# A transformer layer's second half put into one block, with the down weights spilled to HBM and read back

### What does this kernel compute?

```python
x = x + 0.5 * ffn(layernorm(x))        # x is 2 x 1024 x 512
x = x + attention(layernorm(x), Wq, Wk, Wv, Wo)   # 32 query heads, 8 key heads, width 16, causal
x = x + 0.5 * ffn(layernorm(x))        # the same weights a second time

def ffn(x):                            # hidden width 1376, each weight W + b a of rank 16
    return matmul_lora(silu(matmul_lora(x, gate)) * matmul_lora(x, up), down)
```

### What was edited?

`attention`, `output_projection` and `ffn` become one block, `attention_to_end`, with one program for each engine. Wo is loaded and transposed inside attention, at pair 3. The output projection is cut in 16 pieces (four of the contraction for each group), each with its own loads of context and reciprocals: the four pieces of group 0 are multiplied between the score fills of the last pair, those of group 1 and 2 after it, and those of group 3 between the transposes of the second feed-forward's first group. SBUF room for this comes from the down weights: their high and low parts are stored to HBM during the first feed-forward and loaded again, in four steps, once all output rows are stored. In the first layer the statistics of a group follow its residuals in the same step of VectorE's order instead of the next one, and Wq is loaded when merging is through, apart from Wk and Wv, which still wait for the second group's transposes. The diff is cut to its core; the body of the second feed-forward is unchanged.

```diff
...
+        w = {**w, "downH": place("downH", [P, FC, E], F32R, 0), "downL": place("downL", [P, FC, E], F32R, DOWN)}
...
             sp.wait_ge(merge.job_low, len(merge.jobs))
+            heads.load_query_weights(sp, Wq)
             sp.wait_ge(norm.xT_ps, 2 * TILES)
-            heads.load_weights(sp, Wq, Wk, Wv)
+            heads.load_key_weights(sp, Wk, Wv)
             for t in range(1, NGROUP + 1):
                 store(t - 1)
+                if t == 2:
+                    for to, whole in zip(down_spill, down_w):
+                        sp.dma_start(to[:, 0:FC - 1, :], whole[:, 0:FC - 1, :].bitcast(F32)).then_inc(spilled, 16)
+                        sp.dma_start(to[0:FH[-1], FC - 1, :], whole[0:FH[-1], FC - 1, :].bitcast(F32)
+                                     ).then_inc(spilled, 16)
...
                 if t and at == 3:
                     for j in range(TILES):
                         residual(t - 1, j)
-                if t and at == 4:
                     for j in range(TILES):
                         norm1.bn_stats(dve, t - 1, j, (y_done, TILES * (t - 1) + j + 1))
                     norm1.aggregate(dve, t - 1)
...
-def ffn(nc, sem, psum, ident, w, src, dst, name):
...
+def attention_to_end(nc, sem, psum, ident32, w, room, q_parts, k_parts, values, context, recips, Wo, x1, x2, dst,
+                     down_spill):
...
+            def load_piece(n):
+                t, c = divmod(n, CC)
+                b, half = divmod(t, HALVES)
+                columns, heads = slice(GROUP * half, GROUP * half + GROUP), slice(b * HKV + 2 * c, b * HKV + 2 * c + 2)
+                if n >= CRING:
+                    wait_piece(sp, n - CRING)
+                sp.dma_start(c_ring[:, n % CRING, :], context[heads, :, columns].rearrange("g r t -> (g r) t")
+                             ).then_inc(c_in[n % CRING], 16)
+                if n >= RRING:
+                    sp.wait_ge(scaled, n - RRING + 1)
+                sp.dma_start(r_ring[:, n % RRING, :],
+                             recips[heads, :, columns].rearrange("g h t -> (g h) t").unsqueeze(1).broadcast_to(
+                                 [2 * HPG, DH, GROUP])).then_inc(r_in[n % RRING], 16)
+
+            def load_o_res(t):
+                if t:
+                    sp.wait_ge(o_stored, 16 * TILES * t)
+                else:
+                    sp.wait_ge(wo_ps, CC)
+                sp.dma_start(o_res[:], x1[t].rearrange("(j p) d -> p j d", p=P)).then_inc(o_res_in, 16)
+
+            def store_o(t):
+                for j in range(TILES):
+                    sp.wait_ge(o_done, TILES * t + j + 1)
+                    sp.dma_start(x2[t, P * j:P * j + P, :], o_res[:, j, :]).then_inc(o_stored, 16)
+
+            def load_x(t):
+                if t:
+                    sp.wait_ge(norm.xT_ps, TILES * t)
+                else:
+                    sp.wait_ge(probs_free, PROBS + NU * NKV)
+                    sp.wait_ge(o_stored, 16 * TILES)
+                sp.dma_start(x[:], x2[t].rearrange("(j p) d -> p j d", p=P)).then_inc(x_in, 16)
...
+                if g == 1:
+                    sp.dma_start(wo_nat[:], Wo.rearrange("(c p) d -> p c d", p=P)).then_inc(wo_in, 16)
+                if g == NKV - 3:
+                    sp.wait_ge(ctx_stored, 16 * STORES * HKV)
+                    sp.wait_ge(rd_stored, DMA + 16 * HKV)
+                    load_o_res(0)
+                    for n in range(RRING):
+                        load_piece(n)
+                if g == NKV - 1:
+                    for n in range(RRING, 2 * CC):
+                        load_piece(n)
             store(NKV - 1)
+            store_o(0)
+            load_x(0)
+            load_o_res(1)
+            sp.wait_ge(ctx_stored, 16 * STORES * (NKV - 2))
+            sp.wait_ge(rd_stored, DMA + 16 * (NKV - 2))
+            load_piece(8)
+            load_piece(9)
             store_recip(NKV - 1)
+            load_piece(10)
             sp.wait_ge(ctx_stored, 16 * STORES * NKV)
             sp.wait_ge(rd_stored, DMA + 16 * NKV)
+            load_piece(11)
+            load_piece(12)
+            load_piece(13)
+            store_o(1)
+            load_o_res(2)
+            load_piece(14)
+            load_piece(15)
+            load_res(0)
+            store_o(2)
+            load_o_res(3)
+            load_x(1)
+            store_o(3)
+            sp.wait_ge(o_stored, 16 * TILES * NGROUP)
+            for piece, (c0, c1) in enumerate(down_pieces):
+                for to, spilled in zip(down_w, down_spill):
+                    whole = min(c1, FC - 1)
+                    sp.dma_start(to[:, c0:whole, :].bitcast(F32), spilled[:, c0:whole, :]).then_inc(down_in[piece], 16)
...
+            for t in range(1, NGROUP):
+                store_y(t - 1)
+                load_res(t)
+                if t + 1 < NGROUP:
+                    load_x(t + 1)
+            store_y(NGROUP - 1)
...
+            def project(t, c):
+
+                n = CC * t + c
+                pe.wait_ge(c_low, n + 1)
+                for j in range(TILES):
+                    if c == 0 and t == 0:
+                        pe.wait_ge(sm_free, SRING + sm_index(NKV - 1, NS - 1) + 1)
+                    elif c == 0 and t == 1:
+                        pe.wait_ge(st_free, RING + st_index(NKV - 1, NF - 1) + 1)
+                        pe.wait_ge(ctx_free, 1 + 2 * NKV)
+                    elif c == 0:
+                        pe.wait_ge(o_done, j + 1)
+                    last = o_products(pe, t, c, (j,))
+                    if c == CC - 1:
+                        last.then_inc(o_ps, 1)
+                if c < CC - 1:
+                    last.then_inc(piece_ps, 1)
...
+                if g == WO_AT:
+                    for n in range(CC):
+                        turn_wo(n)
                 for what, a, b in order:
                     if what == "scores":
                         scores(g, a)
+                        if g == NKV - 1 and a in (8, 15, 22, 29):
+                            project(0, (8, 15, 22, 29).index(a))
...
+            for t in (1, 2):
+                for c in range(CC):
+                    project(t, c)
+
+            def transpose(t, j):
+
+                pe.wait_ge(norm.low_done, TILES * t + j - 1) if TILES * t + j >= 2 else pe.wait_ge(o_done, 7 + j)
+                norm.transpose(pe, t, j, XT + j % 2)
+
+            for c in range(CC):
+                pe.wait_ge(c_low, 3 * CC + c + 1)
+                for j in (0, 1):
+                    if c == 0:
+                        pe.wait_ge(o_done, TILES + j + 1)
+                    last = o_products(pe, 3, c, (j,))
+                    if c == CC - 1:
+                        last.then_inc(o_ps, 1)
...
+                transpose(0, c)
...
+                        if g == NKV - 2 and a in (30, 32, 34, 36):
+                            piece_high((a - 30) // 2)
+                        if g == NKV - 1 and a in (16, 26):
+                            piece_high(CC + (a - 16) // 10)
...
+            for n in range(CC + 2, PIECES):
+                piece_high(n)
...
+            def piece_scale(n):
+                dve.wait_ge(c_in[n % CRING], 16 * (n // CRING + 1))
+                dve.wait_ge(r_in[n % RRING], 16 * (n // RRING + 1))
+                nc.vector.tensor_tensor(c_ring[:, n % CRING, :], c_ring[:, n % CRING, :], r_ring[:, n % RRING, :],
+                                        ALU.mult).then_inc(scaled, 1)
+
+            def piece_low(n):
+                dve.wait_ge(c_high, n + 1)
+                nc.vector.tensor_tensor(c_cut[:, n % CRING, :], c_ring[:, n % CRING, :],
+                                        c_top[:, n % CRING, :].bitcast(F32), ALU.subtract).then_inc(c_low, 1)
+
+            def piece(n):
+                piece_scale(n)
+                piece_low(n)
+
+            def o_residual(t, j):
+                dve.wait_ge(o_ps, TILES * t + j + 1)
+                dve.wait_ge(o_res_in, 16 * t + 16)
+                nc.vector.tensor_tensor(o_res[:, j, :], psum[:, o_bank(t, j), :], o_res[:, j, :],
+                                        ALU.add).then_inc(o_done, 1)
...
+                if g == NKV - 2:
+                    for n in range(CC):
+                        piece_scale(n)
+                    for n in range(CC):
+                        piece_low(n)
...
+            for j in range(TILES):
+                o_residual(0, j)
+            piece(6)
+            piece(7)
             recip(NKV - 1)
...
-def output_projection(nc, sem, psum, ident, Wo, context, recips, src, dst):
...
+            piece(8)
+            piece(9)
+            for j in range(TILES):
+                norm.bn_stats(dve, 0, j, (x_in, 16))
+            norm.aggregate(dve, 0)
+            for j in range(TILES):
+                o_residual(1, j)
+            piece(10)
+            for j in range(TILES):
+                norm.scale(dve, 0, j)
+            for n in range(11, PIECES):
+                piece(n)
+            for j in range(TILES):
```

(174 more changed lines are left out.)

426 lines of the change are left out of this document (122 added, 304 removed).

### What did one profiled run look like?

One profiled execution on the slowest core, in us unless ns is written; L12 is line 12 of the kernel. 1 busy time (PEld: TensorE's weight loads), 2 busy tenths in 40 slices (PEclk: granted clock), 3 DMA queues, 4 the chain that ended last, 5 costly groups with the idle time before them and its releaser, 6 DMA issues. The chain is left out here.

```text
span 1524.3 us, 19531 instructions
## 1 busy us (share of the span) xinstructions
PE 1383.1 (91%) x7017; PEld 886.6 (58%) x7017; DVE 758.0 (50%) x1951; ACT 530.8 (35%) x1003; POOL 277.6 (18%) x305
## 2 busy tenths in 40 slices
PE   4999999999999738999999999983749999999999
PEld 3787788788787512333333333322537878788787
DVE  5433443443441568888888888812342222232212
ACT  3222221121121103777777777781111111111111
POOL 1111141141151310121221211210001111111111
PEclk9999999999999856999999999996879999999999
DMA  5121131021021162233242242208830020020100
GB/s 188 56 71 42 42 87 42 28 68 61 28 64 37 43 99 29 37 53 56 38 70 40 45 64 38 45 10 190 212 130 28 0 84 0 1 83 1 55 1 28
DMA packets 93904, 87.42 MB, mean 57 GB/s; under 512 B 50304, under 2 KB 58496, under 8 KB 93808
## 3 DMA queue, kind: packets, MB, share of 16 engines
q1 hardware_dynamic: 90368, 85.82, 23.2%
q10 hardware_dynamic: 3440, 0.36, 0.2%
HBM read 59.67 MB, written 25.95 MB: 56 GB/s over the span
## 5 line engine op out<-in xcount | busy, mean ns | idle before, releaser
L1499 ACT ACTIVATE probs<-psum 128x512 f32<-128x512 f32 (+1 forms) x608 | 310.0, 580 | 105.6 <-PE psum L1435 99.6
L1420 PE MATMUL psum<-k_stack,q_stack 96*128 96x512 bf16 (+3 forms) x768 | 236.1, 348 | 34.0 <-DMA k_stack<-k_parts 24.4
L1525 DVE CUSTOM_DVE_ANT_0 masked_scores<-psum,mask 128x128 bf16<-128x128 f32 (+3 forms) x512 | 232.5, 484 | 43.8 <-PE psum L1420 39.4
L1435 PE MATMUL psum<-q_stack,k_stack 98*128 98x512 bf16 (+1 forms) x608 | 217.7, 374 | 6.9 <-ACT probs L1499 3.6
L1522 DVE TENSOR_REDUCE rowmax<-psum 128x1 f32<-128x512 f32 x256 | 175.9, 687 | 10.1 <-PE psum L1420 8.8
L1420 PEld LDWEIGHTS psum<-k_stack,q_stack 96*128 96x128 bf16 x768 | 73.0, 99 | 168.8 <-DVE rowmax L1525 84.5
L1451 PE MATMUL psum<-probs,v_ones 128*32 128x512 f32 (+3 forms) x1536 | 163.5, 498 | 0.6 <-POOL probs L1407 0.3
L1407 POOL TENSOR_SCALAR_AFFINE_SELECT probs<-probs 128x512 f32<-128x512 f32 x128 | 81.5, 637 | 398.7 <-ACT probs L1499 398.7
L1197 DVE SCALAR_TENSOR_TENSOR ffn_hid<-ffn_hid,psum 128x512 f32<-128x512 f32 (+1 forms) x44 | 30.2, 686 | 193.0 <-ACT ffn_hid L1159 193.0
L1435 PEld LDWEIGHTS psum<-q_stack,k_stack 98*128 98x128 bf16 x608 | 58.5, 98 | 107.1 <-ACT probs L1499 77.6
L1091 POOL TENSOR_TENSOR ffn_hidL<-ffn_hid,ffn_hidH 128x512 fp32r<-128x512 f32 (+1 forms) x44 | 57.0, 1296 | 319.3 <-ACT ffn_hidH L1165 319.3
(11 more groups left out here) (147 smaller groups left out, 2552.9 us busy)
## 6 DMA issues: line engine op xcount, KB each, us to landing
q_stack<-q_parts SPq DMA_DIRECT2D x96, 128.0 KB, 4.3
q_parts<-parts SPq DMA_DIRECT2D x48, 128.0 KB, 1.8
ffn_x<-L_attn_x SPq DMA_DIRECT2D x4, 1024.0 KB, 5.9
ffn_res<-L_attn_x SPq DMA_DIRECT2D x4, 1024.0 KB, 7.3
x<-ffn_res SPq DMA_DIRECT2D x16, 256.0 KB, 2.0
context<-ctx_out SPq DMA_DIRECT2D x64, 64.0 KB, 2.2
ctx_sb<-context SPq DMA_DIRECT2D x4, 1024.0 KB, 7.3
recip_sb<-recips SPq DMA_DIRECT2D x32, 128.0 KB, 9.0
```

The source lines that it names most:

```text
L1420: nc.tensor.matmul(psum[:, SM + n % SRING, 0:keys], q[0:SROWS, slot, hh, P * qt:P * qt + P], k[0:SROWS, slot, k0:k0 + keys], start=True, s ...
L1435: nc.tensor.matmul(st_tile(g, n), k[0:MROWS, slot, P * kt:P * kt + P], q[0:MROWS, slot, hh:hh + heads, q0:q0 + w], start=True, stop=True). ...
L1499: nc.scalar.activation(probs[:, u % PROBS, hh:hh + heads, 0:units[u][2]], st_tile(g, a), ACT.Exp, scale=DH ** -0.5).then_inc(st_free, 1)
L1525: nc.vector.tensor_tensor_reduce(out=unused[:, n % SRING, 0:keys], in0=scores, in1=mask[:, BANK - keys:BANK], scale=1.0, scalar=NEG, op0=A ...
```

### What were the times without the change?

| | us |
|---|---|
| median of three runs | 1525.04 |
| lowest, highest | 1522.52, 1530.24 |
| the profiled execution, its time | 1526.26 |
| its span in the trace | 1524.3 |
| PE busy | 1383.1 (91%) |
| DVE busy | 758.0 (50%) |
| ACT busy | 530.8 (35%) |
| POOL busy | 277.6 (18%) |
| mean granted TensorE clock | 0.951 of full speed |

### Did it help?

Faster: a run takes 3.3% less time than it did.

| | us |
|---|---|
| after, median of 4 runs (lowest, highest) | 1474.59 (1473.46, 1475.09) |
| before, median of 4 runs beside them | 1524.11 |
| ratio after to before, 95% interval | 0.9667, 0.9639 to 0.9695 |
| span of the profiled execution after | 1473.1 |

The page after: busy time of each engine, and TensorE's row of the 40 slices (36.8 us each).

What follows compares the result with a forecast made beforehand. The prediction took TensorE's waits and half clock between attention and the second feed-forward as the cost, leaving TensorE's own work: 57 us less there, 3 and 2 more saved, 3 charged, 1525 to 1466 us, range 1448 to 1488.

Steps and rivals of the forecast that it cites:

- I put that stretch at 45 us: From attention's end to the second feed-forward's start: 45 us forecast, in place of roughly 114 us.
- TensorE's 38 us and VectorE's 35: Behind attention: TensorE's products and transposes left after some 15 us move into attention; VectorE's about 60 tiles at 0.61 us.
- partly in chains: Behind attention: VectorE's some 35 us of tiles were said to run partly in chains with ScalarE.
- I expect attention to grow by 12: Attention: some 15 us of TensorE's work moves in, where the last pair leaves it idle 2.35 of 20 us; 12 longer.
- The first layer's earlier statistics and Wq load another 2: First layer: taking statistics earlier and loading Wq earlier was to save 2 us.
- Its start at full clock gives 3 more back: Second feed-forward's start: early products at full instead of partly half clock were to save 3 us.
- I charge 3 for the first step: Second feed-forward: down weights come back during the first gate and up products; 3 us added for the first step.
- The strongest way to a slower end: Projection pieces stall attention's last pairs, 5.6 MB reload delays the second feed-forward's first group; 40 us each, 1546 us; slower 0.03.

### Why the prediction held, and which of its terms did not

The time was forecast as 1466 us in a range of 1448 to 1488 and came out at 1474.6, 49.5 us under the kernel before. Direction, main mechanism and range held. Four terms of the sum were mis-sized, two each way: the stretch behind attention took 20 us more than forecast and attention 4 more, the first layer gained 10 more and the second feed-forward 6 more. Errors of 24 and 16 us offset each other, so that the total is within 9 us is in part luck.

**The main cause.** The stretch from attention's last product to the second feed-forward's first shrank from 114.4 to 64.7 us. With Wo's preparation and the first context pieces put back behind attention's end, all else as changed, the stretch was 99.6 us and the kernel took 1492.4 us. So 35 us of the gain there are work that no longer waits for the end of attention, at a price of 17.6 us in attention: about half of the 35 is TensorE's own work, half are its waits. The other 14.8 are the finer pieces, the last group's projection laid beside the second feed-forward's normalisation, and the single block, which were not separated; 12.6 us of them show as shorter waits for normalised rows.

**The step that failed: "I put that stretch at 45 us".** It took 64.7, 20 more. The step took TensorE's 38 us and VectorE's 35 as running beside each other and added a little for one round trip of the last context. (It read the second feed-forward's start as 1143 us where the row has 1144.2, and attention's end as 1029 for 1029.8, which leaves its 114 us.) TensorE was busy 41.9 us, 4 more, with a granted clock of 0.79 over the stretch, and waited 22.8: 18.4 for cut context, 3.6 for normalised rows, 0.8 for the last copy of the context. What the step left out is transfers first: 14.4 MB in 65 us at a busy share of 0.72, with context and reciprocals issued from one queue in a fixed order with 1 MB loads and stores. With eight loads of reciprocals left out (2.1 MB) the kernel took 1466.2 us, 8.4 less, and the stretch 55.1. Two reorderings that let small loads go first brought 4.3 us together, a difference not clear of noise, and the first of them alone nothing: it took TensorE's wait at the first late piece from 11.9 to 2.1 us and gave back 8.9 two pieces later. So the transfers are shown, by removal, to be a cause of the missing 20 us. How much of it is their bytes, how much the time to issue them and how much the order they stand in stays open.

The 10 us by which the stretch was still too long with those loads left out are read from its trace alone. TensorE waited 9.8 us for the first late piece, whose context load landed 8.2 us after its issue, behind two 1 MB loads. From that landing on, for 26.1 of the 55.1 us, VectorE waited for no transfer: its fixed order, about 2 us a piece with ScalarE's cut in between, set the pace. The step had VectorE as work beside TensorE's and only "partly in chains"; no run changed that order.

**"I expect attention to grow by 12".** It grew by 16.3. From the last row-maximum product to attention's end it took 37.0 us before (1029.8 - 992.8) and 51.9 after (1033.95 - 982.1): 48 products of 0.232 us are 11.1, and 2.8 us are a wait of TensorE for the copy of the context, which ScalarE's fixed order had put behind a cut that waited 5 us for its reciprocals. About 1 us more is the clock behind that wait: 0.76 granted from 1016 to 1021 us, where products began 0.43 us apart instead of 0.23. Wo's transposes, at pair 3, cost little: all the rest of attention grew by 1.5 us.

**"The first layer's earlier statistics and Wq load another 2".** They brought 12. With these two edits alone the kernel took 1511.8 us, 13.8 under the one before, and the statistics alone moved the last group's normalised rows 10.4 of 12.1 us earlier. The prediction had not looked at the waits of the first block, where TensorE waited 1.98 us for normalised rows in each of the first three groups and 1.5 us for weights, 7.5 us in all, and where in two of these groups the granted clock in the 5 us around the transposes behind the wait was 0.66 and 0.68 of full speed, at 1.2 GHz for a part of them. By the Trainium skill, TensorE: Matmul & The Clock Gate, section "HAM oscillation — how this bites in real kernels", a wait for transfers in each step of a loop, in its example a longer one than here, brings the engine back to half clock each time. The trace has that after the shorter waits of 1.98 us too, behind two of three, not behind the third (1.00 behind the wait at 171 us).

**"Its start at full clock gives 3 more back".** The first 48 products took 11.13 us after and 13.73 before, 2.6 us. The stage gained 5.6 us; nearly all the rest is in the down products, 2.74 us for 12 after and 2.80 before, for nearly each of 44 chunks (2.6 us). "I charge 3 for the first step" of the reloaded down weights: TensorE never waited for them.

**The strongest way to a slower end** charged 40 us to stalls of the last pairs and 40 to the reload. The stalls cost 2.8 us and about 1 of clock in the last pair, the reload nothing.

The sum as it came out: -12 in the first layer, +16 in attention, -50 behind it, -6 in the second feed-forward; unrounded -51.1 us between the two traces, against 49.5 between the medians.

### What carries over to other kernels?

Where a block's first loads and weight preparation depend on nothing that the block before makes, moving them ahead pays even if the engine that does them is nearly full there: a stretch lost 35 us, half of them waits, for 17.6 us of attention. Once the compute engines are packed, sum the transfers of the stretch, read the order of their issue, and follow the fixed order of each engine as a chain of its own before giving the stretch a length; here taking away the longest wait only showed the next. And waits of 2 us that recur in each group can be worth more than their sum when the clock falls behind them: here 12 us for 7.5.

### What did the runs show of the hardware that was not expected?

A 256 KB load of reciprocals, each row read for 16 partitions, landed 9.7 to 9.9 us after its issue on the chain of the busy stretch and 5.0 us in the last pair. Reading each row 16 times is not all of it: with the reciprocals of the late pieces left out, a context load of the same size, behind the same two 1 MB loads, landed after 8.2 us. By the Trainium skill, DMA: Bandwidth & Descriptors, section "Anatomy of one DMA — SWDGE (gpsimd) path", a transfer issued by GpSimd takes 2.0 us and its bytes at 436 GB/s, which for 256 KB is an estimate of 2.6 us; here SyncE issues, and both measured times are far above that, with other transfers in flight.

The down products of the second feed-forward were 2% quicker with the weights at another place of SBUF and loaded, not written by an engine: 2.74 against 2.80 us for 12. But the place and the writer by themselves do not explain it: the first feed-forward of the kernel before multiplies by the same weights, at the same place and written by the same engines, and its products were as quick as the changed kernel's. By the view of their source line (ns min, median, max), the kernel before's first and second feed-forward, then the changed kernel's second:

```profile
L864 PE MATMUL psum<-downH,ffn_hidH x176: 389/389/504, 55.7 to 498.6; 128*128 128x512 f32 x160, 96*128 96x512 f32 x16
...
L1114 PE MATMUL psum<-downH,ffn_hidH x176: 393/396/502, 1157.8 to 1520.2; 128*128 128x512 f32 x160, 96*128 96x512 f32 x16
...
L1426 PE MATMUL psum<-ffn_downH,ffn_hidH x176: 389/389/497, 1109.7 to 1469.1; 128*128 128x512 f32 x160, 96*128 96x512 f32 x16
```

What made the second one of the kernel before slower is open.
